# A three-layer graph network: loads two tiles further ahead in the routed stage, and one comparison for four tiles in the first edge stage

## The chip, the cores and the metric

The kernel runs on one core of a Trainium2 chip. The metric is the time of one execution on the device in microseconds; of several timed runs the median is given. In the listings PE is the matrix engine (PEld its weight loads), DVE the vector engine, ACT the scalar engine, POOL the general-purpose engine, SP the engine that here only issues transfers, and SPq the transfers that it issues.

## What is computed

Four layers work on 3125 nodes of 256 features, each added to its input: a graph layer over 50000 edges, a mixture of eight experts, a second graph layer over the same edges, and a routed mixture in which each node uses two of eight experts. Two places matter here. In the first graph layer a message per edge is summed at the receiving node:

```python
m0e = tpw[:, 0] * x0 * sh0[:, None] + tpw[:, 3] * jnp.einsum('ecx,ex->ec', x1, sh1) * inv3
m1e = tpw[:, 1][:, :, None] * x0[:, :, None] * sh1[:, None, :] + tpw[:, 2][:, :, None] * x1 * sh0[:, None, None]
msg0 = jax.ops.segment_sum(m0e, rcv, num_segments=n)
msg1 = jax.ops.segment_sum(m1e, rcv, num_segments=n)
```

and the routed layer takes two experts per node:

```python
topk_vals, topk_idx = jax.lax.top_k(gate_logits, TOP_K)
topk_w = jax.nn.softmax(topk_vals, axis=-1)
h = jax.nn.relu(jnp.einsum('td,edh->teh', x_flat, W1) + b1)
y = jnp.einsum('teh,ehd->ted', h, W2) + b2
out = jnp.einsum('ted,te->td', y, combine)
```

## The kernel before

The program is a row of stages, each written by hand as one block with a list of instructions per engine. Nothing is reordered by a planner: an engine works through its own list, and engines meet at semaphores. `dve.wait_ge(s, 1)` with `dve.sem_inc(s, -1)` behind it takes one token, `then_inc` gives one.

**First edge stage** (`first_edges`, L770). The edges were sorted beforehand into tiles of 128 edges, so that all receivers of one tile lie in one bucket of 125 nodes. One turn handles GT = 4 tiles; there are G = 104 turns. SP loads the four tiles' records (L799, four buffers). POOL gathers the senders' rows with four indirect transfers (L813). ACT makes products (L850) once the gathered rows are there. DVE does the rest (L872 to L900): products into the message buffers, and at L880 the one-hots `same`, a 128x125 matrix per tile that is 1 where the lane number of a column is the receiver's lane of the edge. PE multiplies one-hots and messages (L831, L832), which sums the messages per node, and DVE adds those sums to the nodes' totals two turns later (L767, four times per turn, between the other operations). At the head of a turn DVE waits for the sums of two turns ago (`sum_ready`, taken at L864) and for the gathered rows (`x_ready`, L864 too). The DVE loop holds four turns, so each fourth turn contains the loop's edge.

**Routed stage** (`routed`, L1878). After norm and gates each node's row is scattered twice (POOL, L1984) to a place sorted by expert. The places make XT = 64 tiles of 128 rows, 37 in a first part and 27 in a second (`cut` = 37). Then a loop runs over the tiles. For tile i with slot s = i mod 4:
- SP loads the rows into `xr[s]` (`load`, L1932 to L1935). It waits for `x_free`, which PE gives at L2040 when it begins `hidden` of the tile that used the buffer.
- PE turns the rows (`rows_in`, L2030 to L2034, waits at L2031 for `x_in[s]`), ACT copies them (L2101), PE makes the hidden rows (`hidden`, L2043), DVE copies these (L2226), PE turns them (L2050), ACT adds bias and applies relu (L2107), PE makes the outputs (`output`, L2060), DVE adds the bias (L2235) into `y[s]`, four buffers.
- SP stores `y[s]` (`store`, L1937 to L1940, waits for `y_ready`).

PE's loop body (L2074 to L2078) is, for tile c: hidden(c+2), rows_in(c+3), turn_hidden(c+1), output(c). SP's body (L1944) is store(i), then load(i+4); four loads go ahead of the loop. When the 37 tiles of the first part are stored, POOL gathers from them (L1992), and DVE weights and adds at the end (L2261).

Of the kernel before, what the change touches and what calls it, by code (L numbers as in the profile page):

```python
# [11 lines left out]
ALU = mybir.AluOpType  # L12
# [4 lines left out]
N, D, C, E = 3125, 256, 64, 50000  # L17
P = 125
# [7 lines left out]
GT = 4  # L26
# [5 lines left out]
R, HID = 16, 64  # L32
UNROLL = 4
RING, LEAD, TRAIL = 6, 4, 2
NB = 13
N0 = 6
TW = 12
# [9 lines left out]
XT = sum(PART_TILES)  # L47
# [21 lines left out]
def bc(ap, n, axis):  # L69

    v = ap.unsqueeze(axis)
    shape = list(v.shape)
    shape[axis] = n
    return v.broadcast_to(shape)
# [93 lines left out]
def prepare(nc, ctx, I, S):  # L168
# [4 lines left out]
    with ExitStack() as loc:  # L173
        def tb(name, shape, dt=F32):
            return loc.enter_context(nc.sbuf_tensor(name, shape, dt))

        def level(name):
# [10 lines left out]
        rec = [rec_all[:, s * PT * RW:(s + 1) * PT * RW].rearrange("p (t w) -> p t w", w=RW) for s in range(UNROLL)]  # L188
        run = [S.skip_all[:, :, :].rearrange("p t d -> p (t d)")[:, 0:NB * ET].rearrange("p (b t) -> p b t", t=ET),
               rec_all[:, PT * RW:PT * RW + (NT - NB) * ET].rearrange("p (b t) -> p b t", t=ET)]  # L190
        earlier = tb("earlier_mask", [128, 128])
# [42 lines left out]
        with nc.Block() as block:  # L234
# [268 lines left out]
            def _(dve):  # L503
# [18 lines left out]
                link(ins)  # L522
                parts = ((run[0], 0, NB), (run[1], NB, NT))

# [6 lines left out]
                link(ins)  # L531
                nc.vector.memset(prev[:, 0:NT:NB], 0.0)
                for part, lo, hi in parts:
# [236 lines left out]
def first_edges(nc, ctx, I, S):  # L770
    with ExitStack() as loc:
# [8 lines left out]
        same = [tb(f"same{s}", [L, GT, P]) for s in range(2)]  # L780
# [9 lines left out]
        with nc.Block() as block:  # L790
# [65 lines left out]

            @block.vector
            def _(dve):
                TT, TS = nc.vector.tensor_tensor, nc.vector.tensor_scalar
                dve.sem_inc(sum_free, 2)  # L860

                def done(s):
                    dve.wait_ge(s, 1)
                    dve.sem_inc(s, -1)  # L864

                def body(it, c, sums=True):
                    e, b = Turn(it, c), Turn(it, c - 2)
                    ww, xx, m, v, p = w[e.slot], x[e.slot], ma[e.two], mb[e.two], prod[e.two]
                    if sums:
                        done(sum_ready)  # L870
                    done(x_ready)
                    TT(m[:, :, 0:2 * C].rearrange("p t (i c) -> p t i c", i=2), bc(xx[:, :, 0:C], 2, 2),  # L872
                       ww[:, :, 0:2 * C].rearrange("p t (i c) -> p t i c", i=2), ALU.mult).then_inc(s_a, 1)
                    TT(m[:, :, 2 * C:5 * C].rearrange("p t (k c) -> p t k c", k=3), xx[:, :, C:D].rearrange("p t (k c) -> p t k c", k=3),
                       bc(ww[:, :, 2 * C:3 * C], 3, 2), ALU.mult).then_inc(s_x, 1)
                    if sums:
                        bucket = tile_buckets(nc, S, b)
                        add_sum(nc, S.agg, pss, b, 0, bucket[0]).then_inc(s_acc, 1)
                    for j in range(GT):
                        TS(same[e.two][:, j, :], S.lanes[:, :], ww[:, j, D + 4:D + 5], None, ALU.is_equal)  # L880
                    nc.vector.tensor_copy(S.take[:, bass.ds(e.g * GT, GT)].unsqueeze(2), ww[:, :, :].bitcast(I32)[:, :, D:D + 1])
                    if sums:
                        done(s_acc)
                        add_sum(nc, S.agg, pss, b, 1, bucket[1]).then_inc(s_acc, 1)
                    done(s_a)
                    TT(v[:, :, C:D].rearrange("p t (k c) -> p t k c", k=3), bc(m[:, :, 0:C], 3, 2), bc(ww[:, :, D + 1:D + 4], C, 3), ALU.mult)
                    done(prod_ready)
                    done(s_x)
                    dve.sem_inc(x_free, 1)
                    TT(q[:, :, :], p[:, :, 0, :], p[:, :, 1, :], ALU.add).then_inc(s_q, 1)  # L890
                    if sums:
                        done(s_acc)
                        add_sum(nc, S.agg, pss, b, 2, bucket[2]).then_inc(s_acc, 1)
                    done(s_q)
                    TT(q[:, :, :], q[:, :, :], p[:, :, 2, :], ALU.add).then_inc(s_sum, 1)
                    if sums:
                        done(s_acc)
                        add_sum(nc, S.agg, pss, b, 3, bucket[3]).then_inc(s_acc, 1)
                    done(s_sum)
                    TT(v[:, :, 0:C], q[:, :, :], ww[:, :, 3 * C:D], ALU.mult).then_inc(msg_ready, 1)  # L900
                    if sums:
                        done(s_acc)
                        dve.sem_inc(sum_free, 1)

                body(0, 0, False)
                body(0, 1, False)
                with dve.Fori(0, G // UNROLL - 1) as it:
                    for c in range(2, 2 + UNROLL):
                        body(it, c)
                body(0, G - 2)  # L910
                body(0, G - 1)
                for c in range(G - 2, G):
                    b = Turn(0, c)
                    bucket = tile_buckets(nc, S, b)
                    done(sum_ready)
                    for j in range(GT):
                        add_sum(nc, S.agg, pss, b, j, bucket[j]).then_inc(s_acc, 1)
                        done(s_acc)
# [959 lines left out]
def routed(nc, ctx, I, S, out):  # L1878
# [4 lines left out]
    with ExitStack() as loc:  # L1883
# [37 lines left out]
        with nc.Block() as block:  # L1921
            @block.sync
            def _(sp):
                sp.dma_start(wr[:, :, :], I["Wg"].rearrange("(k p) e -> p k e", p=128)).then_inc(s_w, 16)
                sp.dma_start(br[:, 0, :], I["bg"].broadcast_to([P, NEXP])).then_inc(s_w, 16)
                sp.dma_start(br[:, 1, :], I["bias"].broadcast_to([P, NEXP])).then_inc(s_w, 16)
                sp.dma_start(b1[:, :, :].rearrange("p e m -> p (e m)"), I["b1"]).then_inc(s_w, 16)
                sp.dma_start(b2[:, :, :].rearrange("p e d -> p (e d)"), I["b2"].broadcast_to([128, NEXP * D])).then_inc(s_w, 16)
                take, give = ([t.rearrange("(i p) d -> p i d", p=L) for t in ts] for ts in (S.disp, S.back))
                cut = PART_TILES[0]  # L1930

                def load(i, s, a):  # L1932
                    sp.wait_ge(x_free, 1)
                    sp.sem_inc(x_free, -1)
                    sp.dma_start(xr[s][:, :].unsqueeze(1), take[a][:, bass.ds(i - a * cut, 1), :]).then_inc(x_in[s], 16)  # L1935

                def store(i, s, a):  # L1937
                    sp.wait_ge(y_ready, 1)
                    sp.sem_inc(y_ready, -1)
                    sp.dma_start(give[a][:, bass.ds(i - a * cut, 1), :], y[s][:, :].unsqueeze(1)).then_inc(y_out[s], 16)  # L1940

                def both(lo, hi, stored_part, loaded_part):

                    def body(i, s):  # L1944
                        store(i, s, stored_part)
                        load(i + UNROLL, s, loaded_part)
                    up, down = -(-lo // UNROLL) * UNROLL, hi // UNROLL * UNROLL
                    for i in range(lo, min(up, hi)):
                        body(i, i % UNROLL)
                    if up < down:  # L1950
                        with sp.Fori(up // UNROLL, down // UNROLL) as it:
                            for s in range(UNROLL):
                                body(it * UNROLL + s, s)
                    for i in range(max(up, down), hi):
                        body(i, i % UNROLL)
                sp.wait_ge(s_put[0], 16 * 2 * (PARTS[0][1] - PARTS[0][0]))
                for i in range(UNROLL):
                    load(i, i, 0)
                both(0, cut - UNROLL, 0, 0)
                sp.wait_ge(s_put[1], 16 * 2 * (PARTS[1][1] - PARTS[1][0]))  # L1960
                both(cut - UNROLL, cut, 0, 1)
                both(cut, XT - UNROLL, 1, 1)
                for i in range(XT - UNROLL, XT):
                    store(i, i % UNROLL, 1)
                rows = out.rearrange("(p t) d -> p t d", t=NT)
                for lo, hi in GROUPS:
                    sp.wait_ge(s_x, 1)
                    sp.sem_inc(s_x, -1)
                    sp.dma_start(rows[:, lo:hi, :], S.x[:, lo:hi, :]).then_inc(s_out, 16)
                sp.wait_ge(s_out, 16 * len(GROUPS))  # L1970
# [387 lines left out]
```

## Time and profile before

| | us |
|---|---|
| median of 3 timed runs | 3497.3 (3497.08 to 3502.92) |
| the profiled execution | 3504.83 |
| its span | 3503.1 |
| DVE busy over the span | 1915.4 (55%) |
| PE busy over the span | 2563.9 (73%) |
| first edge stage, first to last gather of POOL | 610.8 to 1222.2 |
| routed stage, first to last turning of rows on PE | 3011.5 to 3441.3 |

The busy shares are means over stages in which different engines are busy, so each stage has to be read by itself: by its slices, by a table of stretches, by its waits, and by the timeline. A timeline row gives the start, the length, the engine, the line, the operation and its operands, how many instructions were merged, and in brackets the idle time before it with what ended that. Two rows of one engine can overlap a little, so the cost of an operation is the distance to the next start. Transfers in SP's queue are listed as SPq.

### The profile page before, as it was taken

The page shows a single profiled execution, that of the slowest core. Times are in us where ns is not written, and L with a number is a line of the kernel's source. Part 1 is how long each engine was busy: PE and PEld are TensorE (multiplying, and loading weights), DVE is VectorE, ACT ScalarE, POOL GpSimd, SP SyncE. Part 2 cuts the span into 40 slices and gives each one's busy share as a digit, 9 for nine tenths or more (in the row PEclk, how much of TensorE's full clock was granted, in tenths as well). Part 3 has the DMA queues.
Part 4 walks back from the last instruction along what each step waited for, and adds up shares of the span by engine and source line. Part 5 has one row for each costly group of instructions (what it writes and reads, how often), then busy time and mean ns, then how long its engine had stood idle before and what let it go on. Part 6 is the DMA issues. An engine that isn't in the chain of part 4 may idle for free. (4 is left out here: it accounts for less than half of the span.)

```text
span 3503.1 us, 48442 instructions
## 1 busy us (share of the span) xinstructions
PE 2563.9 (73%) x10991; PEld 1926.6 (55%) x10992; DVE 1915.4 (55%) x5266; ACT 1401.0 (40%) x4253; POOL 1499.9 (43%) x1366
## 2 busy tenths in 40 slices
PE   1888772666677744799999839889888985466673
PEld 1444331555555533677777637777777775244442
DVE  9533321899999944312221228888888885111113
ACT  0222210555555511233333218777777772122221
POOL 4677776777777700000000016556555541500302
PEclk6899886799999966799999959999999996799987
DMA  4333333566666620400000045444444431211212
GB/s 139 109 130 128 119 116 111 176 182 177 183 182 180 171 80 0 97 1 0 0 0 0 1 153 183 117 118 124 117 118 116 119 93 28 83 39 39 72 44 84
DMA packets 186128, 344.19 MB, mean 98 GB/s; under 512 B 38128, under 2 KB 131865, under 8 KB 184735
## 3 DMA queue, kind: packets, MB, share of 16 engines
q0 software_dynamic: 79408, 220.16, 22.0%
q1 hardware_dynamic: 106589, 122.75, 11.0%
q14 instruction: 107, 0.88, 0.1%
q8 instruction: 24, 0.39, 0.0%
HBM read 247.00 MB, written 95.69 MB: 98 GB/s over the span
## 5 line engine op out<-in xcount | busy, mean ns | idle before, releaser
L1657 POOL DMA_INDIRECT e_got<-table,e_take x416 | 471.4, 1133 | 962.2 <-DVE e_take L1786 648.0
L813 POOL DMA_INDIRECT e_x<-table,e_rec x416 | 485.2, 1166 | 142.9 <-issue 106.6
L831 PE MATMUL e_pss<-e_msg_a,e_same 128*125 128x256 f32 x832 | 285.3, 428 | 250.5 <-PEq L828 250.5
L323 POOL DMA_INDIRECT edge_records<-records,put x392 | 376.2, 960 | 131.6 <-issue 95.1
L831 PEld LDWEIGHTS e_pss<-e_msg_a,e_same 128*125 128x125 f32 x832 | 166.1, 210 | 314.6 <-issue 289.1
L850 ACT ACTIVATE e_prod<-e_x,e_rec 128x64 f32<-128x64 f32 x1248 | 308.8, 333 | 0.0
L360 PE MATMUL pr_psw<-M,r 128*128 128x512 f32 x392 | 220.4, 692 | 120.6 <-PEq L357 120.6
L1290 ACT ACTIVATE m_hid<-m_psh,m_bn 128x375 f32<-128x375 f32 x320 | 178.4, 607 | 321.9 <-ACTq L1285 321.9
L1224 DVE SCALAR_TENSOR_TENSOR x_nodes<-m_pso,m_weights,x_nodes 125x256 f32 (+1 forms) x200 | 82.1, 477 | 375.4 <-DVEq L1220 375.4
L832 PE MATMUL e_pss<-e_msg_b,e_same 128*125 128x256 f32 x832 | 275.4, 416 | 0.0
L1704 PE MATMUL e_pss<-sums,e_same 128*125 128x256 f32 x832 | 256.6, 390 | 2.6 <-PEq L1701 2.4
L455 ACT ACTIVATE r<-pr_psm 128x512 f32<-128x512 f32 x147 | 87.8, 597 | 352.4 <-ACTq L454 352.4
L1705 PE MATMUL e_pss<-e_ush,e_same 128*125 128x192 f32 x832 | 205.5, 329 | 0.0
L1992 POOL DMA_INDIRECT sums<-out_by_expert,ro_slot_of_choice x25 | 30.2, 1208 | 381.7 <-DVEq L2232 253.4
L832 PEld LDWEIGHTS e_pss<-e_msg_b,e_same 128*125 128x125 f32 x832 | 174.7, 210 | 31.9
L360 PEld LDWEIGHTS pr_psw<-M,r 128*128 128x128 f32 x392 | 78.2, 215 | 200.3 <-issue 200.1
L2235 DVE TENSOR_TENSOR ro_y<-ro_ps,ro_b 128x256 f32<-128x256 f32 x64 | 27.2, 424 | 281.8 <-DVEq L2234 281.8
L1342 PE MATMUL m_psh<-m_hT,mw 128*128 128x375 f32 (+1 forms) x640 | 180.6, 436 | 0.0
L1351 PE MATMUL m_pso<-mw,m_hid 128*125 128x256 f32 x800 | 179.2, 379 | 1.5 <-PEq L1348 1.5
L1342 PE MATMUL m_psh<-m_hid,mw 128*128 128x375 f32 (+1 forms) x640 | 175.3, 426 | 0.0
L1820 DVE TENSOR_TENSOR x_nodes<-x_nodes,e_pss 125x256 f32 x416 | 169.2, 407 | 7.2 <-DVEq L1780 7.2
L767 DVE TENSOR_TENSOR sums<-sums,e_pss 125x256 f32 x416 | 170.3, 409 | 5.3 <-DVEq L864 5.3
(359 smaller groups left out, 5524.5 us busy)
## 6 DMA issues: line engine op xcount, KB each, us to landing
e_rec<-edge_records SPq DMA_DIRECT2D x104, 536.0 KB, 4.4
mw<-in_fW SPq DMA_DIRECT2D x16, 512.0 KB
ro_rows<-rows_by_expert SPq DMA_DIRECT2D x64, 128.0 KB, 2.0
out_by_expert<-ro_y SPq DMA_DIRECT2D x64, 128.0 KB, 1.7
e_x<-table,e_rec POOLq DMA_INDIRECT x416
e_got<-table,e_take POOLq DMA_INDIRECT x416
rows_by_expert<-sums SPq DMA_DIRECT2D x4, 1600.0 KB, 21.9
edge_records<-records,put POOLq DMA_INDIRECT x392, 2.5
```

Source lines behind the costliest of these rows:

```text
L323: pool.indirect_dma_start(S.rec, bass.IndirectOffsetOnAxis(put[e.slot][:, j:j + 1], 0), rec[e.slot][:, j, :], None).then_inc(out[e.slot], 16)
L360: ins = nc.tensor.matmul(ps_w[half][:, 2 * i:2 * i + 2, :].rearrange("p t d -> p (t d)"), r[2][:, j * L:(j + 1) * L], M4[:, :, :].rearrang ...
L813: pool.indirect_dma_start(x[e.slot][:, j, :], None, S.table1, bass.IndirectOffsetOnAxis(idx[:, j, D:D + 1], 0)).then_inc(x_in[e.slot], 16)
L831: nc.tensor.matmul(to, same[s][:, j, :], ma[s][:, j, C:C + D], start=True, stop=False)
L832: ins = nc.tensor.matmul(to, same[s][:, j, :], mb[s][:, j, :], start=False, stop=True)
L850: ins = nc.scalar.activation(prod[e.two][:, j, k, :], x[e.slot][:, j, (k + 1) * C:(k + 2) * C], ACT.Copy, scale=w[e.slot][:, j, D + 1 + k: ...
L1290: ins = nc.scalar.activation(hid1[step][:, m, lo:hi], v, ACT.Relu, bias=bn[:, 2, step, k:k + 1], scale=bn[:, 0, step, k:k + 1])
L1342: ins = nc.tensor.matmul(psh[:, 2 * (m % 2) + i, 0:hi - lo], w[:, e, k, m * 128:(m + 1) * 128], src[:, k, lo:hi], start=(k == 0), stop=(k ...
L1351: ins = nc.tensor.matmul(pso[:, j // 2, (j % 2) * D:(j % 2 + 1) * D], src[:, k, j * P:(j + 1) * P], w[:, e, k, :], start=(k == 0), stop=(k ...
L1657: pool.indirect_dma_start(got[s][:, j, C:C + T2], None, S.table2, bass.IndirectOffsetOnAxis(take[s][:, j:j + 1], 0)).then_inc(got_in[s], 16)
L1704: nc.tensor.matmul(pss[s][0:P, j // 2, o:o + D], same[s][:, j, :], m[:, j, :], start=True, stop=False)
L1705: ins = nc.tensor.matmul(pss[s][0:P, j // 2, o + C:o + D], same[s][:, j, :], ush[s][:, j, :, :].rearrange("p k c -> p (k c)"), start=False ...
```

## The change

In the routed stage `LOADS` = UNROLL + 2 = 6. Six loads go ahead of the loop, the fifth and sixth of which wait for the buffers of tiles 0 and 1. In the loop body the load now stands ahead of the store and is for tile i+6. The number of row buffers stays four, so tile i+6 goes into the buffer of tile i+2. The wait for the second part's scatter moves with the first load of that part, from step 33 to step 31. In the first edge stage the four comparisons of one tile each (one tensor, one number per partition) become one of 128x500 with two tensors, each read in a broadcast pattern.

```diff
+LOADS = UNROLL + 2
@@ first_edges, DVE
-                    for j in range(GT):
-                        TS(same[e.two][:, j, :], S.lanes[:, :], ww[:, j, D + 4:D + 5], None, ALU.is_equal)
+                    TT(same[e.two][:, :, :], bc(S.lanes[:, :], GT, 1), bc(ww[:, :, D + 4], P, 2), ALU.is_equal)
@@ routed, SP
                     def body(i, s):
+                        load(i + LOADS, (s + LOADS) % UNROLL, loaded_part)
                         store(i, s, stored_part)
-                        load(i + UNROLL, s, loaded_part)
...
-                for i in range(UNROLL):
-                    load(i, i, 0)
-                both(0, cut - UNROLL, 0, 0)
+                for i in range(LOADS):
+                    load(i, i % UNROLL, 0)
+                both(0, cut - LOADS, 0, 0)
                 sp.wait_ge(s_put[1], 16 * 2 * (PARTS[1][1] - PARTS[1][0]))
-                both(cut - UNROLL, cut, 0, 1)
-                both(cut, XT - UNROLL, 1, 1)
-                for i in range(XT - UNROLL, XT):
+                both(cut - LOADS, cut, 0, 1)
+                both(cut, XT - LOADS, 1, 1)
+                for i in range(XT - LOADS, XT):
```

SP's list at the head of the tile loop, before: `ro_rows` are the row buffers `xr`, `rows_by_expert` the scattered rows, `ro_y` and `out_by_expert` the outputs, `ro_row_buffer_free` is `x_free`; the listing shows the wait for the first part's scatter under the name pr_up_ready. L1951 is the branch into the loop.

```order
L1935 DMA ro_rows<-rows_by_expert 128x256 [waits pr_up_ready,ro_row_buffer_free]
L1935 DMA ro_rows<-rows_by_expert 128x256 [waits ro_row_buffer_free] x3
L1951 UNCONDITIONAL_BRANCH
L1940 ISA [waits ro_y_ready]
L1940 DMA out_by_expert<-ro_y 128x256
L1935 ISA [waits ro_row_buffer_free]
L1935 DMA ro_rows<-rows_by_expert 128x256
```

The same place of SP's list after the change:

```order
L1935 DMA ro_rows<-rows_by_expert 128x256 [waits pr_up_ready,ro_row_buffer_free]
L1935 DMA ro_rows<-rows_by_expert 128x256 [waits ro_row_buffer_free] x5
L1951 UNCONDITIONAL_BRANCH
L1935 ISA [waits ro_row_buffer_free]
L1935 DMA ro_rows<-rows_by_expert 128x256
L1940 ISA [waits ro_y_ready]
L1940 DMA out_by_expert<-ro_y 128x256
```

Five plain loads instead of three stand behind the first, and inside the loop the load with its wait has moved ahead of the wait for `y_ready`.

DVE's list in the first edge stage, one turn from the first addition of sums to the product of the vector messages, before: `e_same` are the one-hots, `e_pss` the sums in PSUM.

```order
L767 TENSOR_TENSOR sums<-sums,e_pss 125x256
L880 TENSOR_SCALAR e_same<-lane_numbers,e_rec 128x125 x4
L881 ISA
L881 COPY source_of_slot<-e_rec 128x4
L767 ISA
L767 TENSOR_TENSOR sums<-sums,e_pss 125x256
L886 TENSOR_TENSOR e_msg_b<-e_msg_a,e_rec 128x4x192
```

The same place after the change, where `add_sum` stands at L768:

```order
L768 TENSOR_TENSOR sums<-sums,e_pss 125x256
L880 TENSOR_TENSOR e_same<-lane_numbers,e_rec 128x500
L881 ISA
L881 COPY source_of_slot<-e_rec 128x4
L768 ISA
L768 TENSOR_TENSOR sums<-sums,e_pss 125x256
L886 TENSOR_TENSOR e_msg_b<-e_msg_a,e_rec 128x4x192
```

Four instructions became one at the same place; nothing else on DVE moved.

## Rows read from the trace of the kernel before

**Rows 1.** The page: DVE's busy tenths in 40 slices of the span.
```profile
DVE  9533321899999944312221228888888885111113
```

**Rows 2.** Stretches, three of them: length, busy us (instructions), granted clock, DMA.
```profile
1600.00:1790.00 190.00, 190.00 (x813) 146.46 (x812) 42.36 (x110) 72.57 (x130) 0.00 (x0) 1.00 0.00 0
3021.50:3441.20 419.70, 290.01 (x1082) 191.39 (x1081) 67.63 (x121) 90.74 (x300) 47.05 (x40) 0.92 0.17 50
611.00:1235.00 624.00, 431.02 (x1648) 336.72 (x1648) 582.01 (x1552) 320.75 (x1352) 484.99 (x416) 0.90 0.62 177
```

**Rows 3.** Waits, 3021.5 to 3441.2: us in total, times, longest.
```profile
PE ro_ps L2034 <- PEq L2032: 128.4, 60, 3.4
```

**Rows 4.** Timeline of PE (start, length, line, [idle before]): first and last of 61.
```profile
3021.53 0.38 PE L2034 MATMUL ro_ps<-ident,ro_rows 128*128 128x128 f32 x2
...
3441.14 0.41 PE L2034 MATMUL ro_ps<-ident,ro_rows 128*128 128x128 f32 x2 [2.12 <-PEq L2032]
```

**Rows 5.** Timeline of the routed stage, one tile and the start of the next.
```profile
3062.12 0.41 PE L2034 MATMUL ro_ps<-ident,ro_rows 128*128 128x128 f32 x2 [2.10 <-PEq L2032]
...
3062.64 0.37 ACT L2101 COPY ro_rows_T<-ro_ps 128x256 f32<-128x256 f32 x1 [4.74 <-ACTq L2100]
...
3062.80 1.92 PE L2060 MATMUL ro_ps<-mw,ro_hidden_T 128*128 x8
...
3064.56 1.88 PE L2043 MATMUL ro_ps<-mw,ro_rows_T 128*128 x4
...
3065.78 0.35 SPq L1940 DMA_DIRECT2D out_by_expert<-ro_y  x1
3066.39 0.34 SPq L1935 DMA_DIRECT2D ro_rows<-rows_by_expert  x1
...
3068.44 0.41 PE L2034 MATMUL ro_ps<-ident,ro_rows 128*128 128x128 f32 x2 [2.00 <-PEq L2032]
...
3071.25 1.98 PE L2043 MATMUL ro_ps<-mw,ro_rows_T 128*128 x4 [0.22 <-issue]
```

**Rows 6.** Timeline of PE: first low-clock tile, and the outputs of the last.
```profile
3095.66 0.66 PE L2034 MATMUL ro_ps<-ident,ro_rows 128*128 128x128 f32 x2 [2.06 <-PEq L2032]
...
3096.97 2.93 PE L2060 MATMUL ro_ps<-mw,ro_hidden_T 128*128 x8
...
3427.92 3.00 PE L2060 MATMUL ro_ps<-mw,ro_hidden_T 128*128 x8
```

**Rows 7.** Groups by shape, POOL: busy us, mean ns, then idle before and releasers.
```profile
L813 POOL DMA_INDIRECT e_x<-table,e_rec x416 | 485.2, 1166 | 142.9 <-issue 106.6 <-POOLq L810 16.9 <-POOLq L808 11.9
```

**Rows 8.** Timeline of the first edge stage: one DVE turn, two PE pairs.
```profile
903.25 0.69 DVE L872 TENSOR_TENSOR e_msg_a<-e_x,e_rec 128x512 f32<-128x512 f32 x1
...
903.86 0.95 DVE L874 TENSOR_TENSOR e_msg_a<-e_x,e_rec 128x768 f32<-128x768 f32 x1
...
904.73 0.41 DVE L767 TENSOR_TENSOR sums<-sums,e_pss 125x256 f32 x1
905.06 0.87 DVE L880 TENSOR_SCALAR e_same<-lane_numbers,e_rec 128x125 f32<-128x125 f32 x4
...
905.85 0.15 DVE L881 COPY source_of_slot<-e_rec 128x4 int32 x1
...
905.94 1.06 PE L832 MATMUL e_pss<-e_msg_b,e_same 128*125 128x256 f32 x2
...
908.54 0.59 PE L832 MATMUL e_pss<-e_msg_b,e_same 128*125 128x256 f32 x2
...
909.40 0.69 DVE L872 TENSOR_TENSOR e_msg_a<-e_x,e_rec 128x512 f32<-128x512 f32 x1 [0.53 <-DVEq L864]
```

**Rows 9.** Waits, 620 to 1235 us.
```profile
DVE e_msg_a L872 <- DVEq L864: 26.8, 46, 1.8
```

**Rows 10.** Timeline of POOL, two gathers of the first edge stage.
```profile
749.42 0.95 POOL L813 DMA_INDIRECT e_x<-table,e_rec  x1 [0.30 <-issue]
...
751.92 2.03 POOL L813 DMA_INDIRECT e_x<-table,e_rec  x1 [0.30 <-issue]
```

More of the change, by code:

```diff
@@ L858, in _ @@
             def _(dve):
-                TT, TS = nc.vector.tensor_tensor, nc.vector.tensor_scalar
+                TT = nc.vector.tensor_tensor
                 dve.sem_inc(sum_free, 2)
```

## The prediction

> **What bounds the kernel now.** I read the page's time slices first, then the table of stretches, then the waits and the timeline inside the two stretches that the diff touches. The slices of DVE [rows 1], 87.6 us each, show stages: from the eighth to the fourteenth slice it is busy 8 or 9 tenths (the first edge stage), in the last six hardly at all (the routed stage). The table of stretches [rows 2] says the same in numbers for all engines. From 611 to 1235 us DVE is busy for 582 of 624 us. From 3021.5 to 3441.2 us PE is busy for 290 of 419.7 us and DVE for 68, so no engine is full there and something else sets the pace.
>
> In the routed stretch the view of waits gives it: PE waits 128.4 us in 60 waits at the line that turns a tile's rows [rows 3], ended by the wait at L2031 for the loaded rows. The timeline of one tile [rows 5] shows the chain that closes on itself. PE starts the output matmuls at 3062.80 and the next hidden matmuls at 3064.56; DVE adds the bias to the outputs; SP issues the store at 3065.78 and, because the load of tile i+4 stands behind that store in its queue, the load at 3066.39; the rows are turned at 3068.44. So 2.05 us after the load's issue PE goes on, having idled 2.00 us. PE finishes tile i, SP only then asks for tile i+4, and PE needs exactly that tile next. The first and the last tile of the steady part start at 3021.53 and 3441.14 [rows 4], 60 tiles apart: 6.99 us per tile.
>
> In the first edge stage DVE sets the pace. One turn of four tiles goes from 903.25 to 909.40 on DVE, nearly all of it work [rows 8], against PE busy for 431 of 624 us [rows 2]. DVE's waits at the head of a turn come to 26.8 us in 46 times between 620 and 1235 us [rows 9].
>
> **The change, part one: the load goes ahead of the store, for tile i+6.** Nothing is added to the computation: the same 64 loads and 64 stores. What moves is SP's queue. A load now waits only for its buffer, which PE frees at the head of hidden(i+2), and that comes before output(i) on PE. So the load cannot hold up the store behind it: by the time store(i) may go, the wait of load(i+6) has ended. The rows of tile i+6 are turned after hidden(i+5), three tiles after the buffer came free. At 4.2 us per tile that is 12 us for a transfer that shows 2.05 us [rows 5]. The store's issue moves behind one load issue, 0.61 us from 3065.78 to 3066.39 [rows 5], with four y buffers behind it, so nobody waits for that. The wait for the second part's twenty scatters stands two tiles earlier in SP's queue, ahead of the loads in step 31; the tile loop is then some 130 us old, and those scatters were started when it began.
>
> What is late next? PE's own work. From turning the rows to the hidden matmuls are 2.44 us (3062.12 to 3064.56) [rows 5]. The hidden matmuls are listed with 1.88 us, but their last end is modelled and overlaps what follows: the output matmuls are listed with 1.92 us and take 1.76 from start to start. So hidden costs 1.88 − 0.16 = 1.72 us, and a tile 2.44 + 1.72 = 4.16 us. At each fourth tile the loop's edge costs PE some more: hidden starts at 3071.25, 2.81 us after its rows and not 2.44 [rows 5], which is 0.09 us per tile. That gives 4.25 us. The other chains fit in it. ACT starts on the turned rows at 3062.64, 0.52 us after PE, and hidden needs them 2.44 us after; DVE's copy of the hidden rows follows hidden at once and PE turns them one tile later. SP issues two transfers per tile, each in some 0.6 us. All have over 1 us left.
>
> The clock is the second half of this sum. In this stretch the granted clock is 0.92 of full on average [rows 2]; a tile at the lower level (1.2 GHz instead of 2.4) starts its outputs 1.31 instead of 0.68 us after the rows and takes 2.93 instead of 1.92 us for them [rows 5, 6], together 1.64 us more. I count 15 such tiles of 60, the first and the last in [rows 6]. Each comes while PE idles 2 us in every 6.4. In the stretch from 1600 to 1790 us PE is busy all the time and its clock is 1.00 [rows 2]. With the waits gone I expect PE to look like that, with one or two low tiles left: 60 × 4.25 + 2 = 257 us. Gain: 419.6 − 257 = 162.6 us. Bounds: 60 × 4.16 = 250 us, a gain of 170; and with all 15 low tiles kept (25 us) a gain of 138 to 140.
>
> **Part two: one comparison for four.** Removed: 416 comparisons of 128x125 by a per-partition scalar. Added: 104 of 128x500 with two tensor operands, both broadcast. In the timeline the four take from 905.06 to 905.85, 0.79 us from start to start [rows 8]. The trace of before has no comparison of 500 columns. The nearest rows are the two-tensor operations of the same turn: 512 columns take 0.61 us from start to start (903.25 to 903.86) and 768 columns 0.87 (903.86 to 904.73) [rows 8]. For 500 columns that makes 0.60 us; the upper bound, if the broadcast costs as much as half again the columns, is the 0.87. I take 0.60, since L874 itself has a broadcast operand and lies on the line. Saved: 0.19 us per turn, 104 × 0.19 = 19.8 us, all of it on DVE's path. Of this, PE takes a part back. DVE's 46 waits [rows 9] are of two kinds: some 25 are the loop's edge, which stays, and some 21 are waits for PE, where its matmuls ran at the lower clock (pairs of 1.06 us beside pairs of 0.59 [rows 8]) and sums_in_psum came late. In those turns PE sets the time and a faster DVE only waits longer: 21 × 0.19 = 4 us. Net 15.8 us; with the bound of 0.87 it is a loss of 104 × 0.08 = 8 us.
>
> Here a rule of the skill speaks against the change. The Trainium skill, page VectorE: DVE Perf Modes, section The perf-mode tier table, says that fp32 operations with one tensor source run at two elements per cycle and those with two tensor sources at one. By the cycle formulas of its section on the TRN2 errata (58 cycles plus the elements over the rate) the four would be an estimated 0.50 us and the one 0.58, a loss of 8 us over 104 turns. The trace disagrees for the four: 0.20 us each from start to start, so that the fixed cost per instruction outweighs the lost rate.
>
> **Who else feels part two: the gathers.** POOL issues four gathers per turn, on average 1.17 us each with 0.30 us between [rows 7], 5.87 us, as long as a DVE turn. But this length is elastic: the gather at 751.92, which ran into DVE's L886 and L890, lasted 2.03 us, the one at 749.42 only 0.95 [rows 10]. Undisturbed, four gathers need 4 × 1.25 = 5.0 us, and DVE's new turn is 5.54 to 5.6. So POOL still keeps up, with about 0.5 us to spare.
>
> The Trainium skill, page SBUF — State Buffer, section SBUF: two separate sides, says that DVE and GpSimd take turns on one pair of ports, each for a whole instruction, and counts a DVE operation with two SBUF inputs as well as one at double rate. By that rule the wide comparison shuts POOL out once for 0.6 us instead of four short times with gaps between; the stretched gather agrees with the rule's mechanism.
>
> **Sum.** The profiled execution took 3504.8 us (span 3503.1 and 1.7 around it). Minus 162.6 and 15.8: 3326.4 us, a ratio of 0.949. The median of the timed runs is 3497.3, 0.2% below the profiled one, so 3319.3; I say 3320 us.
>
> **The rivals.**
> (a) The clock stays low as often as now. For it: the low tiles come at regular distances. Against it: the busy stretch at 1.00 [rows 2]. Time: 23 us more, 3343 us.
> (b) With the load gone, the next wait is not PE's work but a hand-over between ACT, DVE and PE at the loop's edge, where every engine reads expert numbers. For it: these chains have not run at this pace yet. Against: the slack of over 1 us above. One such hand-over takes 0.52 us (PE at 3062.12 to ACT at 3062.64 [rows 5]); exposed in each tile it costs 60 × 0.52 = 31 us, 3351 us.
> (c) The wide comparison costs its upper bound, or POOL falls behind. 16 + 8 us more: 3344 us.
> (d) The change does not do what it says: the earlier load lands no earlier for PE, since the transfers queue behind one another. Then only part two is left, 3481 us. Against it: DMA share 0.17 in the stretch [rows 2].
> (e) Slower than before. The wide comparison makes POOL wait at each gather. At 2.03 + 0.30 us for each of four, a turn would take 9.3 us instead of 5.9 and the stage would grow by 104 × 3.45 = 359 us: 3320 + 16 + 359 = 3695 us. It decides for slower once POOL's turn passes 5.9 + 163/104 = 7.5 us. For it: the stretched gathers are there. Against it: a gather is stretched to the end of the DVE work it ran into, and the rest of the turn stays as it is.
>
> **How the numbers follow.** Forecast 0.75 (3306 to 3335 us), (a) 0.09, (b) 0.06, (c) 0.06, (d) 0.02, (e) 0.02. The range of 3306 to 3350 us takes in the forecast with its bounds, (a) and (c), and leaves out (b), (d), (e) and the tails. A measurement of this kernel can tell about 0.2% from no change. Faster by more than that: 0.97; within it: 0.01; slower: 0.02.
>
> **What the profile after would show.** Part one is right if the waits before the turning of rows are nearly gone, a tile takes 4.2 to 4.3 us, SP issues loads some three tiles ahead, and the granted clock of the tile loop is near 1.00; a clock near 0.92 means (a), PE idling at another line means (b). Part two is right if the wide comparison takes 0.60 us to the next start, DVE's turn is 5.5 us without waits, and its waits for PE grow. DVE waiting for gathered rows (the wait for x_ready) would mean that POOL is the bound. The prediction is wrong if the tile loop takes over 285 us or the first edge stage is longer than before.

## The result, and the profile after

The kernel after the change takes 3274.56 us (median, 3272.06 to 3274.71), the kernel before, run beside it, 3498.41 us. The ratio is 0.9356, 95% interval 0.934 to 0.9373: 224 us less, where 178 were forecast, and outside the forecast range of 3306 to 3350 us. The profiled execution took 3274.56 us with a span of 3272.7 us, so the two profiled spans differ by 230.4 us.

Where do those 230.4 us lie? I cut both spans at the starts of the lines that open a stage's step: the wide multiplication (L872, now L873) in the first edge stage, the maxima (L1797) in the second, the turning of rows (L2034) in the routed one.

| stretch, us | before | after | change |
|---|---|---|---|
| span's start to first L873 | 617.9 | 618.9 | +1.0 |
| first edge stage, first to last L873 | 611.1 | 599.4 | −11.7 |
| from there to the first L1797 | 873.3 | 871.6 | −1.7 |
| **second edge stage**, first to last L1797 | 792.6 | 751.9 | **−40.7** |
| from there to the first L2034 | 116.6 | 116.9 | +0.3 |
| routed stage, its first three tiles | 10.0 | 10.2 | +0.2 |
| routed stage, the 60 tiles behind them | 419.6 | 246.05 | −173.5 |
| rest | 61.8 | 57.7 | −4.1 |

The two stages that the diff edits give 185 us, 7 more than forecast. The rest comes almost whole from the second edge stage, of which no line was changed.

The page of the kernel after shows all three (beside [rows 1] for DVE):

```profile
span 3272.7 us, 48095 instructions
...
DVE  9533322399999993331222213499999999842223
...
PEclk9899987599999996679999996799999999958997
...
q14 instruction: 37, 0.30, 0.0%
```

In the second edge stage DVE is now busy 9 tenths of each slice where it was busy 8. The last line is the queue that brings the engines' instructions: 37 packets now. The same line of the kernel before had been on its page and in none of my sums:

```profile
q14 instruction: 107, 0.88, 0.1%
```

**The routed stage.** The table of stretches after, with the columns of [rows 2]: first the 60 tiles, then the first edge stage, then the second.

```profile
2968.90:3215.00 246.10, 246.10 (x1082) 173.37 (x1081) 66.97 (x120) 90.97 (x300) 47.04 (x40) 1.00 0.29 83
611.00:1222.00 611.00, 424.70 (x1642) 332.34 (x1643) 563.24 (x1236) 320.82 (x1352) 462.76 (x416) 0.91 0.62 181
2090.00:2842.00 752.00, 694.66 (x3876) 584.84 (x3875) 687.67 (x2132) 603.22 (x1854) 467.05 (x399) 1.00 0.46 128
```

PE is busy 246.10 of 246.10 us at a granted clock of 1.00, against 290 of 419.7 at 0.92 [rows 2]. That is 4.10 us a tile. Of the 173.5 us gained, 128.4 were PE's waits [rows 3]; nearly all the rest, 44 us, is PE's own work (290.0 and 246.1 us), most of it in tiles that ran at the lower clock before. In the view of waits of that stretch PE's 60 waits of [rows 3] are gone, and the engines that had been ahead of it wait for it:

```profile
ACT ro_rows_T L2101 <- ACTq L2100: 145.0, 60, 2.4
DVE ro_y L2235 <- DVEq L2234: 106.0, 60, 1.8
```

The timeline of one tile after, in the manner of [rows 5]:

```profile
3059.09 0.38 PE L2034 MATMUL ro_ps<-ident,ro_rows 128*128 128x128 f32 x2
3059.20 0.34 SPq L1935 DMA_DIRECT2D ro_rows<-rows_by_expert  x1
...
3059.59 0.37 ACT L2101 COPY ro_rows_T<-ro_ps 128x256 f32<-128x256 f32 x1 [2.43 <-ACTq L2100]
3059.75 1.89 PE L2060 MATMUL ro_ps<-mw,ro_hidden_T 128*128 x8
...
3061.48 1.88 PE L2043 MATMUL ro_ps<-mw,ro_rows_T 128*128 x4
...
3062.70 0.35 SPq L1940 DMA_DIRECT2D out_by_expert<-ro_y  x1
3063.20 0.38 PE L2034 MATMUL ro_ps<-ident,ro_rows 128*128 128x128 f32 x2
3063.30 0.34 SPq L1935 DMA_DIRECT2D ro_rows<-rows_by_expert  x1
```

The load is issued at 3059.20, 0.11 us after PE starts to turn a tile's rows, and the store waits for its outputs until 3062.70. Nothing that PE needs next stands behind that store. From rows to hidden are 2.39 us, from hidden to the next rows 1.72.

**The first edge stage**, part of one turn in the timeline of the kernel after (beside [rows 8]):

```profile
951.90 0.69 DVE L873 TENSOR_TENSOR e_msg_a<-e_x,e_rec 128x512 f32<-128x512 f32 x1 [0.24 <-DVEq L865]
...
953.71 0.72 DVE L880 TENSOR_TENSOR e_same<-lane_numbers,e_rec 128x500 f32<-128x500 f32 x1
...
954.35 0.31 DVE L881 COPY source_of_slot<-e_rec 128x4 int32 x1
...
954.97 1.55 POOL L814 DMA_INDIRECT e_x<-table,e_rec  x1 [0.30 <-issue]
...
957.93 0.69 DVE L873 TENSOR_TENSOR e_msg_a<-e_x,e_rec 128x512 f32<-128x512 f32 x1 [0.56 <-DVEq L865]
```

The one comparison takes 0.64 us to the next start, where the four took 0.79 [rows 8]; in some turns it is 0.59, and the mean of all 104 is 0.62. DVE's waits at the head of a turn (beside [rows 9]), and the group of gathers (beside [rows 7]):

```profile
DVE e_msg_a L873 <- DVEq L865: 34.2, 68, 2.0
```

```profile
L814 POOL DMA_INDIRECT e_x<-table,e_rec x416 | 462.8, 1112 | 154.0 <-issue 110.3 <-POOLq L811 28.8 <-POOLq L809 14.0
```

In this view the waits grew by 7.4 us and from 46 to 68. Most of the new ones were there before and too short for it, since it takes idle time from 0.15 us on: in one of the loop's four turns the typical idle time ahead of the wide multiplication rose from 0.13 to 0.25 us. With the short ones counted, the idle time ahead of that line in the last 100 turns rose from 32.0 to 36.7 us, by 4.7. POOL's gathers did not get longer, they got shorter (1.11 us for 1.17). The last gathered row of a turn had landed at least 2.4 us before DVE began that turn (turns 9 to 100), so POOL is not the bound.

**The second edge stage.** The stretch of the kernel before that answers to the third one above, and then the waits of DVE in that stage, first before and then after:

```profile
2102.00:2895.00 793.00, 709.94 (x3877) 599.46 (x3877) 687.77 (x2132) 602.34 (x1855) 454.56 (x399) 0.97 0.43 122
```

```profile
DVE e_max L1797 <- DVEq L1780: 98.0, 104, 3.4
```

```profile
DVE e_max L1797 <- DVEq L1780: 57.1, 103, 1.9
```

DVE's work is the same to 0.1 us (687.77 and 687.67). The whole difference is idle time ahead of the maxima that open a turn: 40.9 us. It lies at the loop's edge. DVE's program is a loop of six turns there, run 14 times, and where the loop jumps back its timeline reads, first before and then after:

```profile
2212.86 0.41 DVE L1820 TENSOR_TENSOR x_nodes<-x_nodes,e_pss 125x256 f32 x1
2216.68 0.42 DVE L1797 TENSOR_REDUCE e_max<-sums 128x4 f32<-128x256 f32 x1 [3.40 <-DVEq L1780]
```

```profile
2197.19 0.41 DVE L1820 TENSOR_TENSOR x_nodes<-x_nodes,e_pss 125x256 f32 x1
2198.51 0.42 DVE L1797 TENSOR_REDUCE e_max<-sums 128x4 f32<-128x256 f32 x1 [0.91 <-DVEq L1780]
```

From maxima to maxima, a turn that crosses the loop's edge takes 10.16 us before and 7.66 after, the one behind it 7.64 and 7.27, and the others inside the loop 7.21 to 7.28 in both. That is 2.9 us, 14 times, and so nearly all of the 40.7 us. The view puts the idle time down to a semaphore wait at L1780, but the DMA view of the stage points to something else. The instruction queue, first before and then after:

```profile
q14 instruction: 83, 0.68, 0.3%
```

```profile
q14 instruction: 13, 0.11, 0.0%
```

That is 70 packets of 8.2 KB (0.68 MB over 83) more, five for each of the 14 rounds. Theory A: before, DVE's loop does not stay in the engine's instruction memory and is fetched anew in each round. The change takes 24 DVE instructions out of the program ahead of it (three in each of eight unrolled turns) and so moves the loop to a place where it stays. The rivals: the 40.7 us come by another way in which the place has no part, from the routed part's order or from the faster first stage. In the expectations of the first two experiments A is the theory of the place, and B (and C, where it is named) are such rivals.

### The profile page after: what moved, and what is told of

Same layout as the page of the kernel before. It is cut to its first block and busy times, and to the rows that moved or that the text cites. A ratio compares the mean times of both kernels' runs of the same rounds, so it can differ in the third digit from the quotient of the medians.

```text
span 3272.7 us, 48095 instructions
## 1 busy us (share of the span) xinstructions
PE 2490.2 (76%) x10991; PEld 1884.2 (58%) x10992; DVE 1897.6 (58%) x4954; ACT 1402.5 (43%) x4253; POOL 1491.7 (46%) x1366
## 5 line engine op out<-in xcount | busy, mean ns | idle before, releaser
L1657 POOL DMA_INDIRECT e_got<-table,e_take x416 | 484.5, 1165 | 907.9 <-DVE e_take L1786 647.6
L814 POOL DMA_INDIRECT e_x<-table,e_rec x416 | 462.8, 1112 | 154.0 <-issue 110.3
L848 ACT COPY geometry_of_slot<-e_rec 128x20 f32 x104 | 21.7, 209 | 353.7 <-ACTq L847 353.7
L768 DVE TENSOR_TENSOR sums<-sums,e_pss 125x256 f32 x416 | 170.1, 409 | 3.6 <-DVEq L865 3.6
L1705 PEld LDWEIGHTS e_pss<-e_ush,e_same 128*125 128x125 f32 x832 | 156.9, 189 | 23.7
```

Of the source, the lines that this page charges most:

```text
L814: pool.indirect_dma_start(x[e.slot][:, j, :], None, S.table1, bass.IndirectOffsetOnAxis(idx[:, j, D:D + 1], 0)).then_inc(x_in[e.slot], 16)
L1657: pool.indirect_dma_start(got[s][:, j, C:C + T2], None, S.table2, bass.IndirectOffsetOnAxis(take[s][:, j:j + 1], 0)).then_inc(got_in[s], 16)
L1705: ins = nc.tensor.matmul(pss[s][0:P, j // 2, o + C:o + D], same[s][:, j, :], ush[s][:, j, :, :].rearrange("p k c -> p (k c)"), start=False ...
```

## Experiments

**1. Each part alone.** The routed part without the comparison, and the comparison without the routed part.

```
load_only: the kernel after, with
-                    TT(same[e.two][:, :, :], bc(S.lanes[:, :], GT, 1), bc(ww[:, :, D + 4], P, 2), ALU.is_equal)
+                    for j in range(GT):
+                        TS(same[e.two][:, j, :], S.lanes[:, :], ww[:, j, D + 4:D + 5], None, ALU.is_equal)

compare_only: the kernel before, with
-                    for j in range(GT):
-                        TS(same[e.two][:, j, :], S.lanes[:, :], ww[:, j, D + 4:D + 5], None, ALU.is_equal)
+                    TT(same[e.two][:, :, :], bc(S.lanes[:, :], GT, 1), bc(ww[:, :, D + 4], P, 2), ALU.is_equal)
```

> Part one alone: loads six tiles ahead and ahead of the store, the four comparisons of a turn as in the kernel before. DVE's program is then that of before. Theory A (the unpredicted 40 us of the second edge stage come from where DVE's loop lies in its program, which only the comparison moves): the tile loop at 4.10 us per tile, 174 us less than before, the second edge stage as slow as before (turns at the loop's edge of 10.1 us, some 80 fetches of instructions there); time 3498 - 174 - 4 = 3320 to 3325 us. Theory B (the 40 us come with the new order of SP's queue or with the memory traffic): second edge stage short, 3285 us.

> Part two alone: one comparison for four, SP's queue as before. Theory A: the first edge stage 12 us shorter and the second one 40 us shorter with hardly any fetches of instructions in it, the tile loop as before at 7.0 us per tile: 3498 - 12 - 40 = 3446 us. Theory B: only the 12 us, 3486 us. Theory C (the two parts act only together, by a shift in time): 3486 us as well, and load_only 3285 or 3325.

Load alone: 3327.33 us, ratio 0.9513 (0.9496 to 0.9529), second edge stage 792.7 us. Comparison alone: 3445.99 us, ratio 0.9852 (0.9835 to 0.9868), second edge stage 751.9 us. DVE's waits for the maxima there, of load_only and then of compare_only:

```profile
DVE e_max L1798 <- DVEq L1781: 98.7, 104, 3.5
```

```profile
DVE e_max L1796 <- DVEq L1779: 60.4, 104, 2.6
```

The parts give 172 and 53 us, together 225, beside 224 for the whole. The 40.7 us come with the comparison, not with the routed order. The first edge stage takes 613.0 and 598.6 us, the tile loop 256.4 and 427.6 (here with the tiles at its ends; 256.3 and 429.8 in after and before).

**2. The place of the loop, and nothing else.** 24 instructions that compute nothing are put behind the first edge stage of the kernel after, so that DVE's later code lies where it lay before. A second kernel moves the code of the kernel before by 104 places. I took the packet of 8.2 KB for 128 instructions, so that 104 forward should be as good as 24 back.

```
pad24: the kernel after, with this behind the last sums of first_edges on DVE
+                for i in range(24):
+                    nc.vector.memset(q[:, i // C, i % C:i % C + 1], 0.0)

before_pad104: the kernel before, with the same lines, range(104)
```

> The changed kernel with 24 one-column memsets in DVE's list behind the first edge stage: as many instructions as the comparison takes out ahead of the second edge stage (8 bodies times 3). Everything behind them lies in DVE's program where it lay before the change. They cost some 2 us themselves. Theory A (place in the program): the second edge stage is slow again, 740 to 784 us between the first and the last gather, with 80 instruction fetches; 3275 + 2 + 40 = 3317 us. Rival (the shorter first stage or its timing does it): second edge stage stays short, 3277 us.

> The kernel before with 104 one-column memsets in DVE's list behind the first edge stage, nothing else. The instruction fetches have packets of 8 KB; if an instruction takes 64 bytes, 104 more is the same place within such a packet as 24 fewer (128 to a packet). Theory A with places counted modulo one packet: the second edge stage becomes fast, 40 us less, minus 7 to 10 us for the memsets: 3498 - 40 + 8 = 3466 us. If the place counts otherwise (absolute length, or another period), 3498 + 8 = 3506 us with the stage as slow as before.

pad24: 3315.73 us (0.9478, 0.946 to 0.9495), second edge stage 793.7 us. before_pad104: 3461.88 us (0.9898, 0.9878 to 0.9918), second edge stage 751.8 us. The 24 added instructions take back 41 us though the fast comparison is still there, and 104 added instructions make the kernel before 37 us faster. The added instructions as such cannot be the cause, since they have opposite effects in the two kernels. Theory A holds and its rivals fall: the place decides. The DMA view of that stage, pad24 and then before_pad104:

```profile
q14 instruction: 83, 0.68, 0.3%
```

```profile
q14 instruction: 13, 0.11, 0.0%
```

**3. Which places are bad.** The same lines with other counts, on the kernel after, a single run each (they agree within some 0.1% with medians of the same place: pad24 and pad152). The last four expectations have theories of their own: there A says that the place counts within blocks of 256 instructions, of which two are held, and B within 128.

```
pad12, pad64, pad76, pad92, pad152: range(12), range(64), range(76), range(92), range(152)

pad280:
+                for i in range(280):
+                    nc.vector.memset(q[64 * (i % 2):64 * (i % 2) + 64, i // 2 // C, i // 2 % C:i // 2 % C + 1], 0.0)
```

> The changed kernel with 12 one-column memsets in DVE's list behind the first edge stage, half of the 24 that made the second edge stage slow. If the slow loop comes as soon as the loop's code spreads over one 8 KB packet more, it depends on the place alone, and each pad is either wholly fast (3275 us, 10 fetches in the stage) or wholly slow (3315 us, 80 fetches). No number in between is expected. A gradual effect would give about 3295 us.

> The changed kernel with 64 one-column memsets, half a packet of 128 instructions. As for pad12: wholly fast (3280 us with the memsets' own 4 to 5 us) or wholly slow (3320 us).

> The kernel after with 76 small DVE instructions behind the first edge stage, which puts DVE's loop of the second edge stage 52 instructions behind its place in before. The built program holds that loop as 321 DVE instructions. Theory A: code is kept in two blocks of 256 instructions, so the loop stays resident unless it starts in the last 65 places of a block; the slow places then reach from before's place (slow; 12 ahead of it was fast) to at least 52 behind it. A: slow, second edge stage about 800 us, 83 packets on q14, 3325 us. Theory B: what counts repeats every 128 instructions; it gives no value for this place. The Trainium skill, page Runtime: NRT & Kernel Launch, section Instruction fetch mechanics, states A's rule: blocks of 16 KiB, or 256 instructions, two of them held, and a stall where a taken branch leads out of the two.

> The same with 92 instructions: the loop lies 68 behind its place in before. Theory A (two blocks of 256 instructions, slow stretch of 65 places that begins at most 11 ahead of before's place): the loop has left the slow stretch. Fast: second edge stage 752 us, 13 packets on q14, 3280 us. A rival in which the slow stretch is longer than 65 places (it must end before 104) expects 800 us and 3330 us.

> The same with 152 instructions: the loop lies 128 behind its place in before. Theory B (what counts repeats every 128 instructions, as the experiment with 104 added to before was designed on): slow as before, second edge stage 793 us, 80 packets on q14, about 3320 us. Theory A (it repeats every 256): fast, 752 us, 13 packets, about 3282 us.

> The same with 280 instructions: the loop lies 256 behind its place in before. Theory A: one whole block further, so exactly as before: second edge stage 793 us, 83 packets on q14; the time of the whole has some 15 to 25 us of added instructions in it, about 3335 us. Against A stands any theory in which the place within a block of 256 does not decide: 752 us and about 3295 us. Theory B expects slow here too, so this run is read with the one of 152.

Places are counted from the loop's place in the kernel before; the packets are those of the instruction queue in the second edge stage.

| kernel | place | second edge stage, us | packets | whole, us |
|---|---|---|---|---|
| after | −24 | 751.9 | 13 | 3274.56 |
| pad12 | −12 | 752.0 | 13 | 3277.74 |
| pad24 | 0 | 793.7 | 83 | 3315.73 |
| pad64 | +40 | 810.2 | 82 | 3333.16 |
| pad76 | +52 | 823.9 | 82 | 3347.69 |
| pad92 | +68 | 753.8 | 13 | 3276.61 |
| before_pad104 (from the kernel before) | +104 | 751.8 | 13 | 3461.88 |
| pad152 | +128 | 793.1 | 83 | 3319.32 |
| pad280 | +256 | 792.7 | 83 | 3342.47 |

The row that decides between the two periods is that of pad152, 128 places behind before's:

```profile
q14 instruction: 83, 0.68, 0.3%
```

It is slow, as a period of 128 wants. The period of 256 falls with it, although +52 had come out slow and +68 fast, as that theory said; they do not tell the two apart, and neither does +256. (The whole of pad280 is longer than that of pad152 because its added instructions take over 20 us more ahead of the stage.) The slow places begin after −12 and reach at least to +52, and +68 is fast: a stretch of 53 to 79 places in each 128, if it is one stretch. A simple rule gives such a stretch. The built program holds the loop as 321 DVE instructions. In blocks of 128 it lies in three blocks when it starts in the first 64 places of one (3 × 128 − 321 = 63), and in four from the other 64. That three blocks stay and four do not is read from this fit; how many blocks the engine holds was not measured otherwise.

Inside the slow stretch the cost is not level: 41, 58 and 72 us at 0, +40 and +52. I had expected pad64 at 3320 us, no slower than before's place, and pad76 at 3325 us with a stage of about 800 us; both cost more. The turn behind the loop's edge grows too, from 7.64 us to about 8.7 and 9.8. The traces show a second idle time in it, first pad64 and then pad76:

```profile
2257.12 0.96 DVE L1813 TENSOR_TENSOR e_prod<-e_got,geometry_of_slot 128x768 f32<-128x768 f32 x1 [1.63 <-issue]
```

```profile
2258.11 0.17 DVE L1802 TENSOR_TENSOR e_scaled_unit<-geometry_of_slot,e_ez 128x12 f32<-128x12 f32 x1 [2.03 <-issue]
```

Over the stage these come to 18.4 and 34.6 us in 15 times each, and at the other places of the table they are not there. In the built program the delayed operation is the 18th instruction of the loop at +40 and the 8th at +52. At 0 the next delay comes at the maxima of the second turn, the 59th instruction (0.83 us idle and not 0.46). So the delay moves toward the loop's start by about as many instructions as the loop moves forward, as the first border between two blocks would. The operation ahead of the delayed one (the 15th, the 4th and the 54th instruction) is on time, so at 0 the border lies 56 or 57 instructions into the loop. The loop then touches four blocks of 128 from about −8 to +56, which agrees with every row of the table. That the later delays cost more because DVE reaches the border sooner is a reading; no run tests it.

The Trainium skill, page Runtime: NRT & Kernel Launch, section Instruction fetch mechanics, has the mechanism: a taken branch whose target is no longer held must wait for a fetch. The idle 3.40 us at the jump back, against 0.91, agree. It gives the blocks as 256 instructions of 16 KiB; here packets are 8.2 KB and the period is 128, and the measurement decides.

**4. Order or lead in the routed stage.** The change does two things at once, so each is made alone:

```
load_first_4: the kernel after, with
-LOADS = UNROLL + 2
+LOADS = UNROLL

store_first_6: the kernel after, with
-                        load(i + LOADS, (s + LOADS) % UNROLL, loaded_part)
                         store(i, s, stored_part)
+                        load(i + LOADS, (s + LOADS) % UNROLL, loaded_part)
```

> The changed kernel with LOADS = 4: the load stands ahead of the store, but is again for tile i+4. Its buffer was freed by hidden(i), so SP issues it right behind store(i-1), one tile of PE work earlier than in the kernel before: some 3.9 us before PE turns those rows, against 2.05 us that issue to turning takes. My theory: this order alone hides the load, tile loop at 4.10 us per tile and 3275 us in all. Rival (it is the longer lead of six that counts): PE still waits at the rows, a tile loop between 4.3 and 7.0 us per tile, 3290 us or more.

> The changed kernel with the store ahead of the load again, but the load still for tile i+6. It is issued behind store(i), 0.6 us after it, and its rows are turned two tiles later. My theory: the longer lead alone hides the load too, 4.10 us per tile and 3275 us. Rival (the order is what counts, since the load stays behind the wait for the outputs): 3290 us or more.

Load first with a lead of four: 3277.64 us (0.9353, 0.9338 to 0.9369). Store first with a lead of six: 3273.25 us (0.9345, 0.9329 to 0.936). The waits of PE in the first, from 2975 us on, are two in all; in the second there are none:

```profile
PE ro_ps L2043 <- PEq L2039: 0.8, 1, 0.8
PE ro_ps L2034 <- PEq L2032: 0.3, 1, 0.3
```

Either edit alone gives the gain, to about 2 us: the 60 tiles take 248.2 us with a lead of four and 246.05 with the store first. The rival that each alone leaves 15 us or more (3290 us) falls. In the kernel before the load both stood behind the store and was for a buffer whose rows PE needs next; taking away one of the two breaks the circle. Neither kernel is clearly faster than the one after.

## Why the prediction was right or wrong

**The routed stage: mechanism right, gain too small (162.6 us forecast, 173.5 measured).** The waits are gone, the clock is 1.00, the load is hidden. Rivals (a), (b) and (d) fell: no low clock, no hand-over, no load that lands too late. The stretch of 257 us became 246.05, below even my bound of 250. In the time of a tile three terms were over-sized. From rows to hidden are 2.39 us, not 2.44 (60 × 0.05 = 3 us). The 0.09 us per tile for the loop's edge are not there (5.4 us): PE has no idle time at all now; that the edge's cost hides once PE runs behind its own queue is my reading, and no run tests it. And no low tile is left (2 us). Rival (a) was priced a little too low, at 25 us for 15 low tiles: the trace of before has 16 tiles whose outputs take 2.9 us or more, and PE works 6.18 us in each of them against 4.34 in the other 44, together 29 us.

**The comparison: right in kind, 2 to 4 us too large (15.8 forecast, 11.7 measured, 12.6 between before and compare_only, 13.6 between load_only and after, which differ in it alone).** Its mean is 0.62 us and not 0.60, so 17.2 us are saved and not 19.8. The term for waits, 4 us, measured 4.7, but not for the reason given. It was to come from turns in which PE's sums are late. In turns that began within 0.45 us of PE's last matmul the idle time grew from 13.1 to 14.7 us only. Most of the rest is the turn that went from 0.13 to 0.25 us, and there PE's sums had mostly been ready for longer; what it waits for stays open. That this term had the right size is luck. Rival (c), with its bound of 0.87 us, and rival (e), through POOL, fell: the gathers are shorter than before. By the cycle formula that the prediction took from the Trainium skill, page VectorE: DVE Perf Modes, section The TRN2 errata, this step was to lose an estimated 8 us; the measured gain disagrees, as the row of the four had. The prediction left out what the same section adds, that this formula is too low for single operations, whose measured fixed part is about 150 cycles and not 58. With 150 the estimate from the page is a gain, as measured.

**The sum: this is the step that failed.** It took the gains of the two edited stages from the profiled time and so let every other stage stand as before. The second edge stage got 40.7 us shorter. Made against the profiled time: 3326.4 − 40.7 (second edge stage) − 10.9 (routed) + 4.1 (comparison) − 4.1 (rest) − 0.2 (the four small stretches) = 3274.6, against 3274.56. The last 6.4 us from 3326.4 to 3320, the distance of the profiled run from the median, did not repeat: here both are the same run. Without the 40.7 us the kernel would be in the range, and pad24, the change without the move, is: 3315.73 us. That it lies so near 3320 is luck in part, since 15 us were missing in the forecast (10.9 of the routed gain, 4.1 of the rest) and 10.5 us were too much (4.1 of the comparison's gain, 6.4 of the step to the median). The signs that the prediction set for being wrong, a tile loop over 285 us or a longer first edge stage, did not come either: they too looked at the edited stages alone.

No rival held this either. All five asked what the moved instructions do to the engines, none what fewer instructions do to the place of those behind them. That nothing else on DVE moved, as I wrote of the change, holds for the order; behind the first edge stage every DVE instruction moved by 24 places. The sign was there to see. In that stage DVE was busy 687.77 of 793 us and waited up to 3.4 us at each loop edge, and its instruction queue moved 83 of the span's 107 packets. I had read neither, since the stage was not edited. The fall to 57.7 us behind the last tile is not explained: in the other kernels that stretch takes 57.9 to 60.4, and only before shows 61.8.

## What to carry to other kernels

Cut both spans by stage and compare all of them, the unedited too, before a gain is put down to the edit. Where a long unrolled loop idles at its jump back and the instruction queue shows packets in every round, its place in the program is a cost of its own: an edit anywhere ahead of it can turn that cost on or off (here 41 to 72 us), and a kernel padded back to the old place tells the edit from the move. Where an engine idles for a load that its own last result releases, either issue the load ahead of the store or ask for a tile further on; here one was enough.

## What the runs showed of the hardware

A DVE loop of 321 instructions runs without fetches at some places of the program and is fetched anew in each round at others, with five packets of 8.2 KB a round (70 more in 14 rounds). The pattern repeats every 128 places (slow at 0, +128 and +256, fast at −24 and +104), and 53 to 79 of them are slow; 64 is the number that the block rule of experiment 3 gives. It costs 2.9 us a round at 0 (41 us in 14 rounds) and 5.2 at the worst place measured (+52, 72 us). In the view of waits the idle time at the jump back shows as a semaphore wait, and the second one inside the turn, at +40 and +52, as idle time with nothing that ends it ("issue"); neither shows as a fetch. And two broadcast operands cost DVE little: the comparison of 500 columns takes 0.59 to 0.65 us from start to start, the two-tensor operation of 512 columns 0.61 [rows 8].
